# Experts stage of a fused transformer kernel: entry by batch, router moved behind the first gate/up product, third unit's weights split by another engine

## The diff under test

In the phase stage, the last two steps of the output projection are ordered by batch, so that batch 0 is complete first. In the experts stage, VectorE goes through residual, normalisation, copy and split one batch at a time; TensorE transposes batch 0, begins the first gate/up product, transposes batch 1 inside it, and computes the router's logits behind it. The filler products go from 24 to 6. The high and low parts of the third unit are made by VectorE rather than by ScalarE and GpSimd, ahead of its first multiplication. The two parts of the diff left out merge two semaphores of the kernel's start into one.

```diff
@@ -195,7 +195,7 @@
         LN_OF = {"xattn": 0, "attn": 1, "ffn": 2, "summary": 3, "summary2": 4, "phase": 5, "moe": 6}
         CHAIN = (("summary", 0), ("summary2", 0), ("summary", 1), ("phase", 0), ("summary2", 1), ("phase", 1))
 
-        WARM = {0: 20, 1: 24, 2: 24, 5: 58, 6: 24}
+        WARM = {0: 20, 1: 24, 2: 24, 5: 58, 6: 6}
 
 
         @block.sync
@@ -879,24 +879,26 @@
                     pe.wait_ge(sem("y_gated"), 2 * B)
                     turn_y(0)
 
-            def sum_y(t):
+            def sum_y(t, b):
                 pe.wait_ge(sem("yT_taken"), t + 1)
-                for b in range(B):
-                    for u in range(2 * t, 2 * t + 2):
-                        i = T.matmul(ps[:, 3 + b, 0:D], yT[:, u, b * P:b * P + P], w_out2[:, u], start=(u == 0), stop=(u == 5))
-                    if t == 2:
-                        i.then_inc(sem("phase_out"), 1)
+                for u in range(2 * t, 2 * t + 2):
+                    i = T.matmul(ps[:, 3 + b, 0:D], yT[:, u, b * P:b * P + P], w_out2[:, u], start=(u == 0), stop=(u == 5))
+                if t == 2:
+                    i.then_inc(sem("phase_out"), 1)
 
             pe.wait_ge(sem("y_gated"), 3 * B)
             turn_y(1)
 
             pe.wait_ge(sem("y_scaled"), 3 * B)
-            sum_y(0)
+            for b in range(B):
+                sum_y(0, b)
             pe.wait_ge(sem("last_y_gated"), B)
             pe.wait_ge(sem("state_used"), FT)
             turn_y(2)
-            sum_y(1)
-            sum_y(2)
+            sum_y(1, 0)
+            sum_y(2, 0)
+            sum_y(1, 1)
+            sum_y(2, 1)
 
         def vector_phase(dve, add_previous):
             V = nc.vector
@@ -1099,14 +1101,24 @@
 
         def tensor_experts(pe):
             T = nc.tensor
-            ln_transpose(pe, LN_OF["moe"], 0)
-            pe.wait_ge(sem("xnT_ready"), 4)
-            pe.wait_ge(sem("w_moe"), loaded["w_moe"])
-            for b in range(B):
+            keep_warm(WARM[LN_OF["moe"]], 0)
+
+            def turn_x(b):
+                pe.wait_ge(sem("ln_normed"), B * LN_OF["summary2"] + b + 1)
+                for kt in range(KT):
+                    i = T.transpose(ps[:, 6 * b, kt * P:(kt + 1) * P], xn[:, b, kt * P:(kt + 1) * P], id32[:])
+                i.then_inc(sem("ln_transposed"), 1)
+
+            def route(b):
+
+                pe.wait_ge(sem("xnT_ready"), 4 + b)
+                pe.wait_ge(sem("w_moe"), loaded["w_moe"])
                 for kt in range(KT):
                     i = T.matmul(ps[:, 1, b * 32:b * 32 + 17], xnT[:, kt, b, 3:], w_rt[:, kt], start=(kt == 0),
                                  stop=(kt == KT - 1))
-            i.then_inc(sem("routed"), 1)
+                i.then_inc(sem("routed"), 1)
+
+            turn_x(0)
             turned = 0
             summed = 0
 
@@ -1138,15 +1150,23 @@
                 u, b = k // B, k % B
                 if k >= 4:
                     pe.wait_ge(sem("h_ready"), k - 3)
-                if b == 0:
-                    pe.wait_ge(sem("gu_low"), u + 1)
+                if b == 0 and u == 2:
+                    pe.wait_ge(sem("third_low"), 1)
+                elif b == 0:
+                    pe.wait_ge(sem("gu_low"), u + 1 - (u > 2))
                 for n, (d, c) in enumerate(HALF_PRODUCTS):
-                    if k == 0 and n != 1:
-                        pe.wait_ge(sem(("xe_high", None, "xe_low")[n]), 1)
+                    if k < B and n != 1:
+                        pe.wait_ge(sem(("xe_high", None, "xe_low")[n]), k + 1)
+                    if k == 0 and n == 2:
+                        turn_x(1)
                     for kt in range(KT):
                         i = T.matmul(ps[:, 2 + k % 4, 0:2 * EI], xe_half[:, c, kt, b * P:b * P + P], gu_half[:, u % 2, d, kt],
                                      start=(n + kt == 0), stop=(n == 2 and kt == KT - 1))
                 i.then_inc(sem("gu_projected"), 1)
+                if k == 0:
+                    for b in range(B):
+                        route(b)
+                    b = 0
                 if b == B - 1:
 
                     while turned < DT // 2 and units_of(turned) <= u - 1:
@@ -1175,7 +1195,9 @@
         def pool_experts(pool):
 
             for u in range(UNITS):
-                pool.wait_ge(sem("gu_high"), u + 1)
+                if u == 2:
+                    continue
+                pool.wait_ge(sem("gu_high"), u + 1 - (u > 2))
                 nc.gpsimd.tensor_tensor(gu_half[:, u % 2, 1], unit_weights(u),
                                         gu_half[:, u % 2, 0].bitcast(F32), ALU.subtract).then_inc(sem("gu_low"), 1)
 
@@ -1185,9 +1207,9 @@
                 unit_high(act, u)
             ln_rstd(act, LN_OF["moe"])
             act.wait_ge(sem("logits_taken"), 1)
-            nc.scalar.activation(ex[:, :, 16:17], lg[:, :, 16:17], ACT.Exp, scale=-1.0).then_inc(sem("shared_exp"), 1)
-            act.wait_ge(sem("lg_shifted"), 1)
-            nc.scalar.activation(ex[:, :, 0:16], ex[:, :, 0:16], ACT.Exp).then_inc(sem("routes_exp"), 1)
+            nc.scalar.activation(ex[:, :, 16:17], lg[:, :, 16:17], ACT.Exp, scale=-1.0).then_inc(sem("route_exp"), 1)
+            act.wait_ge(sem("logits_taken"), 2)
+            nc.scalar.activation(ex[:, :, 0:16], ex[:, :, 0:16], ACT.Exp).then_inc(sem("route_exp"), 1)
             nc.scalar.preload_act_table_set("silu_and_others")
             evac = 0
             for k in range(B * UNITS):
@@ -1197,7 +1219,7 @@
                 nc.scalar.activation(esg[:, k % 4], ps[:, 2 + k % 4, 0:EI], ACT.Silu).then_inc(sem("g_gated"), 1)
                 if k % B == B - 1:
                     u = k // B
-                    if u + 2 < UNITS:
+                    if 0 < u < UNITS - 2:
                         unit_high(act, u + 2)
                     while evac < DT // 2 and units_of(evac) <= u - 1:
                         take_H(act, evac)
@@ -1221,19 +1243,63 @@
 
         def vector_experts(dve, add_previous):
             V = nc.vector
-            layer_norm(dve, LN_OF["moe"], add_previous)
-            ln_copy(dve, 5, 0)
-            split_x(dve, xe_half, 0, "xe")
-            dve.wait_ge(sem("routed"), 1)
+
+            def stats(b):
+                add_previous(b)
+                step(dve, V.bn_stats(bn[:, b], x[:, b]))
+
+            def aggregate(b):
+                V.bn_aggr(mv[:, b], bn[:, b]).then_inc(sem("ln_stats"), 1)
+
+            def normalise(b):
+                dve.wait_ge(sem("ln_rstd"), B * LN_OF["moe"] + b + 1)
+                V.tensor_scalar(xn[:, b], x[:, b], mv[:, b, 0:1], rstd[:, b:b + 1], ALU.subtract, ALU.mult
+                                ).then_inc(sem("ln_normed"), 1)
+
+            def turned(b):
+                return ps[:, 6 * b, 0:256].rearrange("p (k l) -> p k l", k=KT)
+
+            def high(b):
+                dve.wait_ge(sem("ln_transposed"), 6 + b)
+                V.tensor_copy(xe_half[:, 0, :, b * P:b * P + P], turned(b)).then_inc(sem("xe_high"), 1)
+
+            def low(b):
+                dve.wait_ge(sem("xe_high"), b + 1)
+                V.tensor_tensor(xe_half[:, 1, :, b * P:b * P + P], turned(b), xe_half[:, 0, :, b * P:b * P + P].bitcast(F32),
+                                ALU.subtract).then_inc(sem("xe_low"), 1)
+
+            def whole(b):
+                V.tensor_copy(xnT[:, :, b, 3:], turned(b)).then_inc(sem("xnT_ready"), 1)
+
+            stats(0)
+            aggregate(0)
+            normalise(0)
+            stats(1)
+            aggregate(1)
+            high(0)
+            low(0)
+            normalise(1)
+            whole(0)
+            high(1)
+            whole(1)
+            low(1)
+            dve.wait_ge(sem("routed"), B)
             V.tensor_copy(lg, ps[:, 1, 0:64].rearrange("p (b n) -> p b n", b=B)[:, :, 0:17]).then_inc(sem("logits_taken"), 1)
             dve.wait_ge(sem("logits_taken"), 1)
             step(dve, V.tensor_reduce(lmax, lg[:, :, 0:16], AX_X, ALU.max))
             V.tensor_tensor(ex[:, :, 0:16], lg[:, :, 0:16], lmax[:, :, None].to_broadcast([P, B, 16]), ALU.subtract
-                            ).then_inc(sem("lg_shifted"), 1)
-            dve.wait_ge(sem("shared_exp"), 1)
+                            ).then_inc(sem("logits_taken"), 1)
+            dve.wait_ge(sem("route_exp"), 1)
             step(dve, V.tensor_scalar(ex[:, :, 16:17], ex[:, :, 16:17], 1.0, None, ALU.add))
             step(dve, V.reciprocal(ex[:, :, 16:17], ex[:, :, 16:17]))
             step(dve, V.tensor_copy(cw[:, :, E:UNITS], ex[:, :, 16:17].to_broadcast([P, B, SHARED])))
+
+            dve.wait_ge(sem("gu_loaded"), 16 * 3)
+            dve.wait_ge(sem("gu_projected"), B)
+            V.tensor_copy(gu_half[:, 0, 0], unit_weights(2)).then_inc(sem("third_high"), 1)
+            dve.wait_ge(sem("third_high"), 1)
+            V.tensor_tensor(gu_half[:, 0, 1], unit_weights(2), gu_half[:, 0, 0].bitcast(F32), ALU.subtract
+                            ).then_inc(sem("third_low"), 1)
 
             def rank(b):
```

(10 more changed lines are left out.)

## The computation

```python
def _L1_ffn_ref(hidden_states, gate_w, expert_gate_up, expert_down, shared_gate_up, shared_down, shared_gate_vec):
    E, K, I, SI = (16, 4, 176, 704)
    x = hidden_states.reshape(-1, H)
    router_logits = x @ gate_w.T
    routing_probs = jax.nn.softmax(router_logits.astype(jnp.float32), axis=-1)
    topk_w, topk_idx = jax.lax.top_k(routing_probs, K)
    topk_w = topk_w / topk_w.sum(axis=-1, keepdims=True)
    combine = (jax.nn.one_hot(topk_idx, E, dtype=x.dtype) * topk_w[..., None]).sum(1)
    shared = _silu_mul(x @ shared_gate_up.T, SI) @ shared_down.T
    shared = shared * jax.nn.sigmoid(x @ shared_gate_vec.T)
    ...  # each expert: h = silu_mul(x @ w_gu.T); acc += h @ w_d.T * cw
    return (shared + sparse).reshape(orig_shape)
...
x = x + _L1_attn_ref(_layernorm(x, axis=-1), ...)
x = x + _L1_ffn_ref(_layernorm(x, axis=-1), ...)
```

## Baseline

| what | value |
|---|---|
| median time | 423.85 us |
| profiled execution: time, span | 424.59 us, 422.8 us |
| TensorE busy in the span | 392.6 us (93%) |
| VectorE, ScalarE, GpSimd busy | 301.0, 264.3, 206.6 us |
| granted TensorE clock, mean | 0.996 |

### Profiler output for the unedited kernel

The page is one execution under the profiler, slowest core; times in us unless marked ns, Lnnn a source line. Parts: engine busy times, 40 slices in busy tenths (PEclk is TensorE's granted clock), DMA queues, the critical chain, the costliest instruction groups (busy, mean ns, idle before and its releaser), DMA issues.

```text
span 422.8 us, 14336 instructions
## 1 busy us (share of the span) xinstructions
PE 392.6 (93%) x6016; PEld 328.7 (78%) x6016; DVE 301.0 (71%) x685; ACT 264.3 (63%) x543; POOL 206.6 (49%) x257
## 2 busy tenths in 40 slices
PE   7979999999999999888999988799889998999997
PEld 4657667777667777668999987678778887989995
DVE  6687989997888887756988887586996757212220
ACT  2467878878888888965546533532999236444441
POOL 2377757666567765105554610610498636445530
PEclk9989999999999999999999999999999999999999
DMA  4097651542321100370000044030000490000000
GB/s 158 2 313 224 206 178 48 178 129 82 103 62 37 31 28 5 114 314 1 2 2 1 2 149 193 9 129 2 2 2 2 184 370 2 2 1 2 0 2 25
DMA packets 10832, 34.78 MB, mean 82 GB/s; under 512 B 2192, under 2 KB 7312, under 8 KB 8976
## 3 DMA queue, kind: packets, MB, share of 16 engines
q1 hardware_dynamic: 10480, 33.08, 22.8%
q10 hardware_dynamic: 288, 0.79, 0.5%
HBM read 33.60 MB, written 0.26 MB: 80 GB/s over the span
## 4 chain that ended last, share of the span: by engine, by line
PE 69%; DVE 15%; POOL 7%; issue 4%; ACT 3%; DMA 1%; SPq 0%; DVEq 0%; POOLq 0%; ACTq 0%
PE ps L1669 9%; PE ps L1624 8%; PE ps L1147 8%; PE ps L1133 6%; PE ps L406 5%; PE ps L1656 3%; PE ps L1639 3%; PE ps L392 3%; PE ps L467 3%; PE ps L875 3%; PE ps L857 2%; PE ps L352 2%; PE ps L816 2%; PE ps L823 2%; PE ps L435 1%
## 5 line engine op out<-in xcount | busy, mean ns | idle before, releaser
L1590 ACT ACTIVATE sb_arena<-ps 128x1024 f32<-128x1024 f32 x128 | 123.5, 1019 | 22.1 <-PE ps L1656 21.9
L1669 PE MATMUL ps<-sb_arena 128*25 128x128 f32 (+1 forms) x2048 | 69.6, 276 | 0.9 <-issue 0.8
L1669 PEld LDWEIGHTS ps<-sb_arena 128*25 128x25 f32 (+1 forms) x2048 | 50.7, 98 | 8.5 <-issue 1.4
L1624 PE MATMUL ps<-sb_halves 128*128 128x512 f32 x192 | 54.6, 420 | 1.7 <-DVE sb_arena L1395 1.0
L1179 POOL TENSOR_TENSOR sb_halves<-sb_big,sb_halves 128x704 fp32r<-128x704 f32 x20 | 33.7, 1687 | 38.7 <-ACT sb_halves L1173 38.7
L1245 DVE SCALAR_TENSOR_TENSOR sb_arena<-ps,sb_w_q,sb_arena 128x176 f32<-128x176 f32 x40 | 15.9, 401 | 42.7 <-ACT sb_arena L1197 42.5
L1624 PEld LDWEIGHTS ps<-sb_halves 128*128 128x128 f32 x192 | 34.6, 193 | 14.6 <-issue 6.2
L1147 PE MATMUL ps<-sb_halves 128*128 128x352 f32 x240 | 42.9, 332 | 2.0 <-POOL sb_halves L1179 2.0
L496 POOL TENSOR_TENSOR sb_halves<-sb_big,sb_halves 128x256 fp32r<-128x256 f32 x28 | 21.0, 771 | 45.5 <-ACT sb_halves L480 45.5
L1484 POOL TENSOR_TENSOR sb_big<-sb_arena 128x256 f32<-128x256 f32 x31 | 19.0, 612 | 49.2 <-DVE sb_arena L1356 49.2
L1147 PEld LDWEIGHTS ps<-sb_halves 128*128 128x128 f32 x240 | 39.1, 189 | 3.3 <-DVE sb_arena L1245 1.7
(11 more groups left out here) (234 smaller groups left out, 837.0 us busy)
## 6 DMA issues: line engine op xcount, KB each, us to landing
sb_arena<-in_ctx SPq DMA_DIRECT2D x32, 128.0 KB, 2.1
sb_mid<-in_w_down SPq DMA_DIRECT2D x1, 3584.0 KB, 12.6
sb_big<-in_w_gu SPq DMA_DIRECT2D x1, 3520.0 KB, 11.8
sb_mid<-in_w_ffn SPq DMA_DIRECT2D x3, 768.0 KB, 4.5
sb_big<-in_w_gu SPq DMA_DIRECT2D x1, 2112.0 KB, 7.3
sb_big<-in_w_q SPq DMA_DIRECT2D x2, 1024.0 KB, 5.8
sb_big<-in_w_k SPq DMA_DIRECT2D x2, 1024.0 KB, 5.6
sb_big<-in_w_v SPq DMA_DIRECT2D x2, 1024.0 KB, 5.8
```

The source lines that it names most:

```text
L1590: nc.scalar.activation(probs[:, n % P_SLOTS].rearrange("p a g n -> p a (g n)"), ps[:, bank:bank + 2], ACT.Exp, scale=XD ** -0.5).then_inc( ...
L1624: i = T.matmul(ps[:, 7], ctx_half[:, t % 2, c, kt], wkv_half[:, d, kt], start=(n + kt == 0), stop=(n == 2 and kt == KT - 1))
L1669: i = T.matmul(ps[32 * gg:32 * gg + m, 6, j * P:(j + 1) * P], v_sb[:, t % V_SLOTS, 4 * gg + j, head], probs[:, n % P_SLOTS, a, gg], start= ...
```

## On the chip

New time over old: 0.9968, so close to no change.

The changed kernel took 422.52 us (median of 22 executions, 421.28 to 428.92), the kernel before beside it 424.09 us (22 executions). The ratio is 0.9968 with a 95% interval of 0.9956 to 0.998: 1.36 us faster, 0.85 to 1.87.

What follows compares the result with a forecast made beforehand. TensorE was taken to bound the kernel from 362.3 us on; 1.1 us from the entry and the changed stalls made the tenth product about 2.1 us earlier, so 423.85 - 2.1 = 421.8 us, between 421.0 and 423.0.

Steps and rivals of the forecast that it cites:

- From product eleven on TensorE bounds the kernel: From 362.3 us to the end: TensorE busy 57.47 of 57.70 us at full clock, its work and order unchanged.
- The reordered entry brings the end of product four 1.1 us forward: Start of the experts stage: batch 0 complete 0.9 us earlier, product four ending near 350.2 instead of 351.34, 1.1 us gained.
- The third unit on VectorE removes the stall of 1.45 us: Ahead of product five: VectorE's copy and subtraction end by about 350.1, so the stall goes and product five starts about 350.4.
- A new stall of 0.7 us ahead of the fourth unit: After product six: the fourth unit's parts come 2.9 us after product four, near 353.1, a new stall of about 0.7 us.
- The stall of 0.56 us ahead of product nine disappears: TensorE's later idle time of 0.56 us, spent waiting for GpSimd's low parts, was to vanish.
- the 2.05 us of the sum: Total of the entry's terms: the tenth product ends about 2.1 us earlier, and this is carried to the end.
- The strongest way to the other side: Early products: clock falls to half, four us of products take eight, time 425.8 us; chance of slower 0.05.

## Afterwards

### Why the prediction was right, and where its terms were off

**What made the kernel faster: the third unit's weights left a chain that hangs on the router, and the earlier entry then had something to gain.** The kernel went from 424.09 to 422.52 us, a ratio of 0.9968 (0.9956 to 0.998), and the forecast was 421.8 us, 421.0 to 423.0. The gate/up products are numbered one to forty here, two to a unit, so the third unit's are five and six. Before, product five stood still for 1.45 us for a chain on ScalarE and GpSimd (router exponentials, 1.28 us table load, two silus, high part, low part) that begins with the router, and the new entry doesn't bring the router forward: the table load began 10.04 us after the start of the phase stage's last transposition before, and 9.99 us after it in the changed kernel. TensorE's earlier start alone only makes it wait longer, until VectorE takes the third unit out of that chain. With the third unit left on ScalarE and GpSimd, and all the rest of the change made, the kernel measured 424.24 us beside 424.12, ratio 1.0008 (0.9992 to 1.0024): nothing. With the third unit on VectorE in the old entry it measured 422.81 us, ratio 0.9961 (0.9945 to 0.9977).

**That the parts bring more together is read from the traces, and the times don't confirm it.** From the start of the phase stage's last transposition to the end of the span, a measure that leaves out the scatter of the kernel's first 15 us, the traces have 84.45 us before, 84.42 with the entry by batch alone, 83.56 with the third unit's split alone and 82.64 with both: 0.03, 0.89 and 1.81 us less. Left in the old entry, the split still has the fourth unit's parts ready only 2.9 us behind a product four that comes as late as ever. The entry needs its cut from 24 to 6 fillers: with 24 of them the whole change had 84.01 us, more than the split alone. Each of these is one execution, and by the measured times the whole change (0.9968) is no better than the split alone (0.9961), where the 0.92 us between the two traces would be 0.0022. How much the entry adds to the time of an average execution is open.

**From product eleven on TensorE bounds the kernel, and what is won before it reaches the end: right.** Product eleven came 1.87 us earlier after the reference point and the end 1.81 us. TensorE was busy 53.54 of 54.00 us from 363.4 us on, at full clock.

**The reordered entry brings the end of product four 1.1 us forward: right in the sum, by two errors that cancel.** It ended at about 349.3 us, 11.9 us after the reference point, where it was 13.0 us: 1.05 us. The first residual addition began 0.67 us earlier where 0.9 us were forecast, since the last projection products waited 0.3 us for VectorE's copy. So the first product began 6.38 us after the reference point, the start of that last transposition, where the forecast (344.4 us) had 6.05; from there to the end of product four it took some 5.6 us where the forecast had 5.8.

**The third unit on VectorE removes the stall of 1.45 us: right.** The copy took 0.53 us and the subtraction 0.89 us, 1.4 us together where 1.8 us was the bound, and ended at 349.04. VectorE's evacuation of product one, which product five needs, followed at 349.00, as forecast. The weight loads of products five and six waited 0.36 us for it; the row of the matmuls shows no gap there.

**A new stall of 0.7 us ahead of the fourth unit: right**, with 0.66 us.

**The stall of 0.56 us ahead of product nine disappears: wrong in part.** GpSimd's part for the fifth unit was there 0.5 us before VectorE had evacuated product five, and that evacuation held product nine: the weight loads, which had waited 0.77 us there before, still waited 0.31 us. The step that failed is "the 0.56 us stall disappears": it looked at one releaser only. On VectorE that evacuation stood behind a router multiplication of 32 columns that took 1.22 us and ended with GpSimd's subtraction, where it had taken 0.19 us before, with GpSimd idle. With that multiplication moved behind the evacuation the wait was gone, and the stretch from the reference point to the end fell to 82.24 us from 82.64. These 0.40 us are more than the 0.24 us by which the trace's 1.81 stays under the 2.05 us of the sum. That VectorE blocks until the end of GpSimd's instruction is also what the Trainium skill says in "SBUF — State Buffer", section "SBUF: two separate sides": the port pair that both share is an exclusive lock, held for a whole instruction. This case's trace agrees: the multiplication ended 0.04 us after GpSimd's subtraction, and a held copy ahead of it 0.02 us after the one before.

**The strongest way to the other side, a fall of the granted clock to half: it exists, smaller than priced and in a part of the executions.** In the profiled execution of the changed kernel without any fillers the clock was 0.50 to 0.66 between 346 and 350 us and products two to six took 6.63 us rather than 5.42; the forecast had 4 us. In the changed kernel 3 of the 20 executions compared had a mean clock of 0.988, and their median is 423.88 us; that of the other 17 is 422.34 us. The means are 422.64 us of all 20 and 422.42 us of the 17, with 423.98 us before, so the falls take about 0.2 us of the 0.45 us that separate the measured gain, 1.36 us, from the trace's 1.81. The rest lies within the interval and is not explained. That these falls belong to the thin fillers is supported by counts: in the four kernels with the entry by batch and at most 6 fillers, 17 of 52 executions had a mean clock of 0.988 or less; in the same entry with 24 fillers or with 8 more in the gap, none of 16; in the kernel before and in the split alone, 1 of 56. That 0.988 means a fall in this place was seen in two traces and taken over for the others. What sets the share within the thin-filler kernels is open. It isn't TensorE's work ahead of the fall alone: the changed kernel (3 of 20) and the one with the third unit left on ScalarE and GpSimd (7 of 10) run the same TensorE program up to product four.

### What to carry to other kernels

When a stage starts earlier, look up what its first stall hangs on before counting the gain: if the chain of the other engines doesn't move with it, the stall grows by what was won, and two changes whose traces are 0.0 and 0.9 us shorter alone may have one that is 1.8 us shorter together. For a gain well below the scatter of whole executions, measure in the trace from a fixed event just ahead of the change, check that the stretch behind it is equally long in all traces (here within 0.1 us), and keep the times for the verdict: here they show the gain, but not the share of each part. When an engine waits for several things, ask for each of them when it comes; the stall that was to disappear had a second releaser. Fillers that are taken out of TensorE's way can be put into a gap that is idle anyway: 8 of them cost nothing here by the trace (82.54 against 82.64 us).

### What the runs showed of the hardware

- The granted clock fell to 0.50, 1.2 GHz, for some 3.4 us (estimated from the windows' means) while TensorE was busy without a break. The thinly used stretch lay before it: in the execution without fillers, 0.44 and 0.38 us busy in the microseconds from 342 and 343, then 1.00 and 0.83, and the fall at 346 us. The same work does not always end so: in those two microseconds TensorE was 0.75 and 0.26 us busy in the profiled execution of the changed kernel, which kept 1.00 throughout, and 0.77 and 0.24 us in that of the kernel with the third unit left on ScalarE and GpSimd, where the clock was 0.60, 0.50, 0.50 and 0.69 in the four microseconds from 346 us.
- A copy of 16 columns on VectorE with a single input (L1320) took 1.28 us while GpSimd subtracted, and ended 0.02 us after it; in the execution without fillers, where it fell ahead of GpSimd's instruction, it took 0.17 us. So copies between SBUF tiles are held too, not only operations with two inputs. Not every operation is: a reduction of 128 columns to 32 in SBUF (L1324) took 0.37 us beside GpSimd's subtraction, as it did before with GpSimd idle, and multiplications with one operand in PSUM kept their 0.40 us.
- Beginning at the same instruction, two executions of the same opening differ by 1 us within the first 15 us, as much as the change under study brings.
